# Two chained cross-attention layers on one core: narrow column tiles for the matmuls, spaced loads, GELU steps moved to GpSimd

## The edit

- A helper `mm4` cuts the stationary operand into pieces of 32 columns and issues one matmul for each, with the same moving operand and with the output at partitions 0, 32, 64 and 96. `scores`, `chunk`, `K`, `V`, `Q`, `WO`, `FC` and `PJ` go through it. The transposes, `weigh` and a few matmuls of the setup stay.
- The context is loaded in four transfers of 384 KB (three of the twelve row tiles each) and one of 65 KB, two units apart: units 43 to 51 in even blocks, 23 to 31 in odd ones. Before each part SP waits until TensorE has reached that unit.
- The second group's keys and queries are fetched at unit 37 (before: 26), the third's at 41 (before: 40).
- In attending blocks ACT no longer scales and adds; POOL adds a constant column (1/0.044715 before the first product, 1 before the second) in an instruction of its own and then multiplies, and the tanh has the scale.

```diff
+CTX_PARTS = 4
+CTX_STEP = 2
-FETCH_AT = (24, 26, 40)
+FETCH_AT = (24, 37, 41)
...
-        def ctx_load(sp, blk_b, after_misc):
-            if after_misc is not None:
-                hold(sp, misc_ready, after_misc)
-            sp.dma_start(ctxn[:, 0:NT - 1, :], ctx[blk_b, 0:FULL, :].rearrange("(p j) d -> p j d", j=NT - 1)
+        def ctx_load(sp, blk_b, k):
+            if k == CTX_PARTS:
+                sp.dma_start(ctxn[0:LAST, NT - 1, :], ctx[blk_b, FULL:S, :]).then_inc(ctx_in, 16)
+                return
+            w = (NT - 1) // CTX_PARTS
+            js = slice(w * k, w * k + w)
+            sp.dma_start(ctxn[:, js, :], ctx[blk_b, 0:FULL, :].rearrange("(p j) d -> p j d", j=NT - 1)[:, js, :]
                          ).then_inc(ctx_in, 16)
-            sp.dma_start(ctxn[0:LAST, NT - 1, :], ctx[blk_b, FULL:S, :]).then_inc(ctx_in, 16)
...
-                    if blk.n0 < 14 and (u == CTX_LOAD_AT[blk.par] if blk.attends else piece == ("K", 1, 1)):
-                        ctx_load(sp, next_ctx(blk), blk.misc(("T", NT // 2)) + 1)
+                    for k in range(CTX_PARTS + 1):
+                        if blk.n0 < 14 and (u == CTX_LOAD_AT[blk.par] + CTX_STEP * k if blk.attends else piece == ("K", 1, 1)):
+                            if k == 0:
+                                sp.wait_ge(misc_ready, blk.misc(("T", NT // 2)) + 1)
+                            if blk.attends:
+                                sp.wait_ge(scores_ready, 104 * n + 2 * u)
+                            ctx_load(sp, next_ctx(blk), k)
...
             def cube(blk, k):
-                hold(pool, square_ready, 4 * blk.post_b + k + 1)
+                n = 4 * blk.post_b + k + 1
+                pool.wait_ge(square_ready, n)
+                pool.tensor_tensor(z2[:, :, :], z2[:, :, :], inv_b_col.unsqueeze(1).broadcast_to([P, 2, T]), ALU.add
+                                   ).then_inc(square_shifted, 1)
+                pool.wait_ge(square_shifted, n)
                 pool.tensor_tensor(z2[:, :, :], z2[:, :, :], z[:, :, :], ALU.mult).then_inc(cube_ready, 1)
...
-                act.activation(tk, zk, ACT.Square).then_inc(square_done, 1)
-                act.wait_ge(square_done, 4 * blk.post_b + k + 1)
-                act.activation(tk, tk, ACT.Identity, bias=one_col, scale=GELU_B).then_inc(square_ready, 1)
+                act.activation(tk, zk, ACT.Square).then_inc(square_ready, 1)
...
+            def mm4(into, weights, moving, start, stop):
+                rows = weights.shape[-1]
+                for r0 in range(0, rows, P // 4):
+                    r1 = min(r0 + P // 4, rows)
+                    ins = mm(into[r0:r1, :], weights[:, r0:r1], moving, start=start, stop=stop)
+                return ins
...
-                    ins = mm(p_sc[0:rows, half, T * q:T * q + T], kst[0:RB, h, P * j:P * j + rows],
-                             qst[0:RB, h, :], start=True, stop=True)
+                    ins = mm4(p_sc[0:rows, half, T * q:T * q + T], kst[0:RB, h, P * j:P * j + rows],
+                              qst[0:RB, h, :], start=True, stop=True)
```

More of the change, by code:

```diff
@@ L358, in build @@
         hid_biased = sem("hid_biased")
-        square_done = sem("square_done")
+        square_shifted = sem("square_shifted")
         square_ready = sem("square_ready")
         cube_ready = sem("cube_ready")
-        tanh_done = sem("tanh_done")
+        tanh_shifted = sem("tanh_shifted")
         tanh_ready = sem("tanh_ready")
@@ L613, in _ @@
                 pool.memset(vals[k][:, :, :, DH], 1.0).then_inc(const_made, 1)
-            pool.wait_ge(pool_step, 4)
+            pool.wait_ge(pool_step, 5)
             pool.wait_ge(const_made, 12)
@@ L632, in cube @@
             def cube(blk, k):
-                hold(pool, square_ready, 4 * blk.post_b + k + 1)
+                n = 4 * blk.post_b + k + 1
[3 more added lines that the diff above has]
+                pool.wait_ge(square_shifted, n)
                 pool.tensor_tensor(z2[:, :, :], z2[:, :, :], z[:, :, :], ALU.mult).then_inc(cube_ready, 1)
             def gelu(blk, k):
-                hold(pool, tanh_ready, 4 * blk.post_b + k + 1)
+                n = 4 * blk.post_b + k + 1
+                pool.wait_ge(tanh_ready, n)
+                pool.tensor_tensor(z2[:, :, :], z2[:, :, :], one_col.unsqueeze(1).broadcast_to([P, 2, T]), ALU.add
+                                   ).then_inc(tanh_shifted, 1)
+                pool.wait_ge(tanh_shifted, n)
                 pool.tensor_tensor(g_t[:, 2 * k:2 * k + 2, :], z2[:, :, :], z[:, :, :], ALU.mult).then_inc(gelu_ready, 1)
@@ L764, in tanh @@
                 act.wait_ge(cube_ready, 4 * blk.post_b + k + 1)
[L765 to L770, removed]
+                act.activation(tk, tk, ACT.Tanh, scale=GELU_A * GELU_B).then_inc(tanh_ready, 1)
             def exps(blk, u):
@@ L1133, in chunk @@
                     s0 = 2 * CS * half + CS * w
-                    ins = mm(p_mx[:, c % 2, w, 0:CW], qst[0:RA, h, P * t:P * t + P], kst[0:RA, h, s0:s0 + CW],
-                             start=True, stop=True)
+                    ins = mm4(p_mx[:, c % 2, w, 0:CW], qst[0:RA, h, P * t:P * t + P], kst[0:RA, h, s0:s0 + CW],
+                              start=True, stop=True)
                 ins.then_inc(chunk_ready, 1)
@@ L1174, in do_piece @@
                         rhs = ctxt[:, 4 * ck:4 * ck + 4, c, :] if ck < 3 else ctxt[:, NT - 1, c, 0:LAST]
-                        ins = mm(res[:, 0:w], wk[blk.prep][:, c, P * mo:P * mo + P], rhs,
-                                 start=(c == 0), stop=(c == CH - 1))
+                        ins = mm4(res[:, 0:w], wk[blk.prep][:, c, P * mo:P * mo + P], rhs,
+                                  start=(c == 0), stop=(c == CH - 1))
                 elif kind == "V":
```

24 lines of the change are left out of this document (11 added, 13 removed).

## The computation

```python
# layer 0
a = layer_norm(ctx, gamma, beta)
Q, K, V = x @ Wq.T, a @ Wk.T, a @ Wv.T
x = x + tanh(gate) * (softmax(Q K^T / 4) V) @ Wo.T
# layer 1
q = layer_norm(x, ln1_w, ln1_b) @ q_w + q_b
k, v = ctx @ k_w + k_b, ctx @ v_w + v_b
h = x + (softmax(q k^T / 4) v) @ cproj_w + cproj_b
out = h + gelu(layer_norm(h, ln2_w, ln2_b) @ fc_w + fc_b) @ proj_w + proj_b
```

## The kernel as it stood

| | |
|---|---|
| median of 3 executions | 2037.35 us (2036.52 to 2040.63) |
| profiled execution | 2044.37 us, span 2042.5 us, mean granted clock 0.981 |
| PE busy | 1960.1 us (96%), 14,940 matmul rows |
| DVE, ACT, POOL busy | 1417.5 us (69%), 1298.0 us (64%), 424.1 us (21%) |
| HBM read and written | 125.33 MB and 48.16 MB, 85 GB/s over the span |

### Its profile

One profiled execution on the slowest core, in us unless ns is written; L12 is line 12 of the kernel. 1 busy time (PEld: TensorE's weight loads), 2 busy tenths in 40 slices (PEclk: granted clock), 3 DMA queues, 4 the chain that ended last, 5 costly groups with the idle time before them and its releaser, 6 DMA issues.

```text
span 2042.5 us, 38305 instructions
## 1 busy us (share of the span) xinstructions
PE 1960.1 (96%) x14940; PEld 1053.3 (52%) x14940; DVE 1417.5 (69%) x2389; ACT 1298.0 (64%) x2327; POOL 424.1 (21%) x441
## 2 busy tenths in 40 slices
PE   5899999999999999999999999999999999999996
PEld 4345545455554545555554555545555554554544
DVE  3677777767677776777767676686767777676742
ACT  2166656667666675667756676666766667665773
POOL 2041113103141132311232022310323103111110
PEclk8799989999999999999999999999999999999998
DMA  6435152341515242251522515143241525214100
GB/s 150 126 83 150 45 140 54 97 107 58 123 43 129 68 126 60 54 150 37 138 63 71 130 35 149 41 112 92 79 102 51 129 60 139 63 37 114 30 7 6
DMA packets 142698, 176.01 MB, mean 86 GB/s; under 512 B 35092, under 2 KB 113085, under 8 KB 140469
## 3 DMA queue, kind: packets, MB, share of 16 engines
q1 hardware_dynamic: 140373, 170.67, 32.0%
q10 hardware_dynamic: 2144, 2.90, 0.6%
HBM read 125.33 MB, written 48.16 MB: 85 GB/s over the span
## 4 chain that ended last, share of the span: by engine, by line
PE 76%; DVE 6%; SPq 5%; ACT 5%; DMA 4%; POOL 3%; issue 2%; ACTq 0%
PE p_sc L1114 18%; PE p_acc L1147 18%; PE p_mx L1134 14%; PE p_misc L1182 9%; PE p_misc L1175 6%; DMA scr_k<-parts 3%; PE p_misc L1220 2%; PE p_misc L1208 2%; PE p_misc L1168 2%; DVE maxes L869 2%; SPq L499 2%; SPq L486 2%; PE p_misc L1214 2%; ACT prob L779 2%; DVE rest L949 2%
## 5 line engine op out<-in xcount | busy, mean ns | idle before, releaser
L869 DVE TENSOR_REDUCE maxes<-p_mx 128x1 f32<-128x802 f32 x1024 | 985.7, 984 | 336.1 <-PE p_mx L1134 332.1
L779 ACT ACTIVATE prob<-p_sc 128x512 f32<-128x512 f32 (+1 forms) x1664 | 963.1, 596 | 328.7 <-PE p_sc L1114 326.7
L1114 PE MATMUL p_sc<-qst,kst 100*128 100x256 bf16 (+1 forms) x3328 | 647.3, 276 | 23.3 <-ACT prob L779 22.1
L1134 PE MATMUL p_mx<-kst,qst 97*128 97x401 bf16 x2048 | 528.0, 339 | 10.1 <-DVE maxes L869 9.2
L1147 PE MATMUL p_acc<-prob,vals 128*17 128x256 f32 x6656 | 523.1, 386 | 0.2
L1114 PEld LDWEIGHTS p_sc<-qst,kst 100*128 100x128 bf16 (+1 forms) x3328 | 262.0, 99 | 505.5 <-ACT prob L779 215.1
L622 POOL TENSOR_TENSOR parts<-rest,parts 128x512 bf16<-128x512 f32 (+1 forms) x144 | 139.7, 970 | 638.5 <-DVE parts L960 638.4
L1147 PEld LDWEIGHTS p_acc<-prob,vals 128*17 128x17 f32 x6656 | 110.4, 95 | 243.4 <-issue 195.2
L1134 PEld LDWEIGHTS p_mx<-kst,qst 97*128 97x128 bf16 x2048 | 192.9, 99 | 54.3 <-DVE maxes L869 26.3
L1182 PE MATMUL p_misc<-wv,ctxt 128*128 128x256 f32 x800 | 193.5, 383 | 2.0 <-DVE rest L949 2.0
L1175 PE MATMUL p_misc<-ctxt,wk 128*128 128x512 f32 x488 | 191.1, 514 | 1.4 <-ACT vals L733 0.7
(11 more groups left out here) (143 smaller groups left out, 1084.3 us busy)
## 6 DMA issues: line engine op xcount, KB each, us to landing
kst<-scr_k SPq DMA_DIRECT2D x384, 200.1 KB
scr_k<-parts SPq DMA_DIRECT2D x96, 384.0 KB, 3.1
ctxn<-in_ctx_dram SPq DMA_DIRECT2D x16, 1536.0 KB
qst<-scr_q SPq DMA_DIRECT2D x384, 32.0 KB, 2.9
scr_q<-parts SPq DMA_DIRECT2D x16, 384.0 KB, 3.1
xin<-in_x_dram SPq DMA_DIRECT2D x8, 256.0 KB, 2.8
out_dram<-y SPq DMA_DIRECT2D x8, 256.0 KB, 2.0
scr_k<-parts SPq DMA_DIRECT2D x32, 48.8 KB, 2.3
```

The source lines that it names most:

```text
L779: act.activation(prob[0:rows, u % 2, 2 * half:2 * half + 2, :].rearrange("p h t -> p (h t)"), p_sc[0:rows, half, :], ACT.Exp).then_inc(exp ...
L869: dve.tensor_reduce(maxes[:, c:c + 1], p_mx[:, c % 2, :, 0:CW], AX.XY, ALU.max).then_inc(chunk_done, 1)
L1114: ins = mm(p_sc[0:rows, half, T * q:T * q + T], kst[0:RB, h, P * j:P * j + rows], qst[0:RB, h, :], start=True, stop=True)
L1134: ins = mm(p_mx[:, c % 2, w, 0:CW], qst[0:RA, h, P * t:P * t + P], kst[0:RA, h, s0:s0 + CW], start=True, stop=True)
```

## Forecast, written ahead of the run

PE was taken as the bound, busy 96% of the span, with gaps where the stationary operand changes width. From 2044.4 us, -144 - 10 + 10 + 5 + 15 + 1 gave 1921, so a median of 1914; range 1875 to 2010.

## Timing with the edit

| | before | after |
|---|---|---|
| median | 2036.93 us (2036.41 to 2040.63, 4 runs) | 1950.06 us (1946.40 to 1953.20, 4 runs) |
| profiled execution, span | 2044.37, 2042.5 us | 1946.40, 1944.6 us |
| mean granted clock | 0.981 | 0.977 |

A forecast was written before the change was run, and what follows sets the result against it.

The forecast's parts named there:

- Term 1: On PE, 1,533 changes between wide and narrow stationary operands go, 0.094 us each: -144 us, between 130 and 161.
- Term 2: On PE, four narrow matmuls side by side stream as fast as one wide: 0 us, at worst 152 more.
- rival of the instruction rate: PE cannot issue some 75,000 instructions fast enough, slower at about 2,300 us; chance 0.12.
- that of the code: Nearly 300 instruction packets in place of 118, some landing late: 100 us, 2,014 us in all; chance 0.09.
- Terms 3: Odd blocks: context in parts and a later second fetch shorten ACT's waits for stores of `K`: -10 us.
- Term 4: Odd blocks, unit 31: DVE newly waits for the last context part: +10 us, between 0 and 25.
- Term 5: GELU pieces: two steps move from ACT to POOL, making each chain 1.1 us longer: +5 us, 14 at most.
- Term 6: DVE's reductions lag behind the faster PE in units with two chunks: +15 us, 69 if it never caught up.
- the light unit: Sign of being right: a unit without a piece takes 1.25 us in the timeline, 1.44 before.
- the gaps around `T`: Sign of being right: on PE, gaps of 0.1 us remain around the transposes `T` alone.
- DVE's wait: Sign of the new wait: DVE waits for the context in odd blocks.
- no wait of over 5 us for stores: Sign that the spaced context and moved fetch work: no more ACT waits of over 5 us for stores.

The follow-up runs named there:

- e5: The change with wide `mm` again in the calls of `K`, `V`, `Q`, `WO`, `FC` and `PJ`: 2,009.0 us, 0.9855 of the kernel before.
- e6: The change with wide `mm` again in the calls of `scores` and `chunk`, pieces staying narrow: 2,059.7 us, 1.0103 of the kernel before.
- e3: The change with the context in one transfer and the second fetch at unit 26 again: 1,961.4 us, 0.9624 of the kernel before.
- e12: e7 with the context of even blocks loaded from unit 24 in place of 43: 1,919.4 us, 0.9416 of the kernel before.
- e2: The change with `mm` in place of `mm4`, keeping its loads, fetch and GELU: 2,052.6 us, 1.0068 of the kernel before.
- e7: The change with the context of odd blocks loaded from unit 19 in place of 23: 1,928.2 us, 0.9455 of the kernel before.
- e4: The change with the two additions of the GELU on ACT again: 1,952.0 us, 0.9569 of the kernel before.
- e8: The change with DVE's chunk reductions over the first 401 of 802 columns only: 1,921.8 us, 0.9423 of the kernel before.
- e9: e7 with `T`, `XT` and `HT` in column tiles too, as matmuls with the identity: 1,966.7 us, 0.9621 of the kernel before.

## Afterwards

### Why the prediction held, and where its terms were off

The time came out at the upper end of the forecast (1875 to 1950, with 1914 as its sum) and inside the range (to 2010): the mechanism was right, four sizes were off, and one wait was not foreseen. That the sum is off by only 36 us is in part luck. Term 1 was some 32 us too small, and with it at the 176 us worked out below, what takes back comes to 89 us, where the forecast had 21.

- **Term 1, the changes of form: right, too small.** A pair costs 0.23 (1.45 to 1.22 in the median light unit), 0.115 for a change; 1,533 of them are 176 us, not 144, and above the bound of 161. The step that failed took 0.02 off the exit for the later start of the fourth head: that time comes back too, since `weigh` now holds 0.43 from its start to that of `scores`. Against it, a unit with `T` takes 1.93 where it took 1.88 before: some 6 us over 128 units. e5 and e6 show that the form is the cause. The Trainium skill ("TensorEngine Tiling (Array Packing)", "Key Properties") says that a change of the tiling mode drains TensorE. The trace agrees that a change costs time, 0.115 us; that this time is a drain no run here shows.
- **Term 2, four for one at nothing: right.** Eight quads of `V` take 1.72 us (778.98 to 780.70 in the timeline of PE), as its eight wide matmuls in the earlier trace rows would by their 0.215 each; a pair of `scores` keeps 0.22. The Trainium skill ("TensorE: Matmul & The Clock Gate", "Measured speedup vs the span model") would give a quad 1.3 times its one matmul, an estimate from its factor of 3.07 for four tiles. This trace shows no such factor. The rival of the instruction rate fell too: 32 matmuls and 32 loads pass in 1.21 us, 0.019 for each instruction. So did that of the code: the instructions now come in 294 packets, as expected, but between 101 and 1905 us PE idles for only 0.5 us with "issue" before it.
- **Terms 3 and 4 together: -11 us by e3, where -10 and +10 were forecast.** Each was too small. Term 3 took the ACT waits for stores from the trace of a slower kernel (33.5 us, of which 12.2 lie in the setup and only 21.3 in the attending blocks); with TensorE faster, the loads of before make these 21.3 us 48.0 (e3), and between e3 and the best place for the loads (e12) lie 42 us. Term 4 had the right mechanism and place, but not the size: beside wide matmuls it was 15 us (e2), two in each block, but after the change e7 gives back 22 us, some three in each block. The step that failed counted the room that TensorE has and nothing behind it: in four of the seven blocks TensorE's clock falls to half behind the wait, as in the stretch shown above, and `weigh` then takes 0.86 (739.82 to 740.68 in the timeline of PE). Units 32 to 36 take 3.9 to 4.5 us longer there than in e7, in the other three blocks 2.1 to 3.4.
- **Term 5, the GELU: nothing by e4**, where +5 was forecast; the bounds held it.
- **Term 6, DVE late: about 28 us by e8, not 15**, within the bound of 69. The figure is rough, since e8 makes DVE shorter everywhere, in the setup too.
- **Not in the sum: the maxima.** The spaced parts of even blocks are not spaced, since two fetches fill SP's queue just ahead of them, and they meet the round trip of `MX(4)`. e12 gives back 9 us. The prediction counted the issues that the fetch was moved past, not those it was moved in front of.

Together: 2037 - 176 + 6 + 28 + 22 + 9 = 1,926, from differences of runs that need not add exactly. The 28 and the 22 share a part, since in e7 the weight loads' waits for the reductions fall from 65.6 to 53.4 us by themselves. At least 24 us up to 1,950 are not assigned by any run. Among the waits of PE those for `p_misc`, which DVE (the rest of `K` and `Q`) or ACT (a save of `FC`) has yet to empty, grew by about as much, from 2.8 to 27.3 us; in the change they read

```profile
PE p_misc L1116 <- ACT z L766: 8.2, 6, 1.4
PE p_misc L1242 <- DVE rest L958: 6.8, 10, 1.4
PE p_misc L1116 <- DVE rest L958: 5.7, 10, 2.2
...
PE p_misc L1186 <- DVE rest L958: 3.4, 6, 0.6
PE p_misc L1215 <- DVE rest L958: 3.2, 7, 0.9
```

No run took them away, so that they are the missing 24 us is not shown.

Of the things that were to show it, the light unit (1.22 for 1.25), the gaps around `T` (0.13 and 0.15 for 0.1) and DVE's wait came about as written. ACT was to have no wait of over 5 us for stores, and still has one of 10.5; but that one stands in the setup, as 11.3 us did before, and in the attending blocks the longest is 4.0 (before: 5.3).

### What to carry to other kernels

Where every matmul of a stretch can take the same quarter-wide form as its neighbours, the change between forms goes away, and that alone pays: converting the pieces alone brought nothing here (e6), and converting all but the pieces brought 29 us where converting both brought 87 (e5). When the bound engine gets faster, take each wait for a transfer again from the point where the new schedule issues it: the two placings of the loads, a wait hidden before and a queue of issues, were worth 31 us of the 119 that the last version (e12) gains. Small transfers on whose return a group begins want large loads kept out of the stretch before them.

### What the runs showed of the hardware

- Between narrow matmuls a column tile begins its next matmul as soon as it is free itself. In a tile of 65 rows `scores` leave one quarter of the array idle, and there the chunk starts 0.10 us ahead of the second head's `scores`, which stand before it in the program. The release does not come ahead: of the chunk's last seven matmuls the one that carries it starts first, and the reduction still begins at 783.15, when all seven have ended (timeline of PE and DVE in the change):

```profile
782.36 0.29 PE L1116 MATMUL p_sc<-qst,kst 100*32 100x256 bf16 x3
782.37 0.34 PE L1116 MATMUL p_mx<-kst,qst 97*32 97x401 bf16 x1
782.47 0.28 PE L1116 MATMUL p_sc<-qst,kst 100*32 100x256 bf16 x3
782.54 0.55 PE L1116 MATMUL p_mx<-kst,qst 97*32 97x401 bf16 x7
...
783.15 0.99 DVE L878 TENSOR_REDUCE maxes<-p_mx 128x1 f32<-128x802 f32 x1 [0.23 <-PE p_mx L1116]
```

- An f32 transpose takes one pass of 0.11 us for 128 columns (the starts of the last three lie 0.11 apart in a `T`), an f32 matmul with the identity two (e9: 0.87 us for eight passes).
- A wait of 3.7 us on DVE cost TensorE twice, in idle time and in clock: PE was busy for 0.67 of the 2 us up to 738 and for 1.36 of those up to 740, in which the granted clock fell from 1.00 to 0.50, and it stood there for the next 6 us.
- The 6 KB of maxima took 1.8 us to HBM with no context issued just ahead of them and 5.6 us behind three 384 KB loads (e12, e7).
